# A two-layer transformer step on one core: pooling masks as matrix products, 39 expert slots for 40, and a reordered adapter and quantization

## The chip, the core and the metric

The kernel runs on one core of a Trainium2 chip. TensorE (PE) multiplies matrices into PSUM, VectorE (DVE) and ScalarE (ACT) work element by element, GpSimd (POOL) and SyncE (SP) here mostly issue transfers. Each engine runs its own instructions in order, and semaphores join them. The metric is the time of one execution on the device in microseconds, the median of three runs.

## The reference, cut to what matters

```python
x = x + attn0(cond0(x))                  # gated traces, then a scan attention
x = x + moe(pool(x))                     # masked attention pooling, then 8 experts, top 2, and a shared one
x = x + attn1(adapter(x))                # an adapter for each sequence, quantized causal attention
x = x + float8_matmul(category(x))       # a weight matrix for each sequence

def pool(h):                             # one of three masks for each sequence
    scores = tanh(h @ W1 + b1) @ v
    mask = where(kind == 0, l <= j, where(kind == 1, l >= j, l != j))
    p = softmax(where(mask, scores[:, None, :], -1e30))
    return (p @ h) / mask.sum(-1)

def adapter(h):
    y = h + relu(h @ Wd[id] + bd[id]) @ Wu[id] + bu[id]
    return layernorm(y) * g[id] + b[id]

def bitlinear(x, w, g):                  # for q, k, v and the output
    y = g * (x * rsqrt(mean(x * x) + 1e-6))
    s = 127 / clip(max(abs(y)), 1e-5)
    return (round(y * s) / s) @ ternary(w).T
```

The input is 8 sequences of 256 tokens with 256 channels, float32.

## The kernel before

The tokens are cut into four tiles of 512 (two sequences each). Two tiles make a pair, and all stages but the experts' handle a pair as two streams, u = 0 and 1: stream 0 lives in `arena`, stream 1 in `expert_w`, and each has four PSUM banks (`s.bank(0..3)`). The order on each engine is written out by hand: each engine has its own function for a stage, which loops over the streams, waits for a signal (`wait_ge`), and gives another. The helper `step` records an instruction, gives its signal and, unless `wait=False`, waits on the same engine for its end.

There are three stages:

1. For each of two pairs, `condition`, `scan_attention` and `pool_prompt` (written out twice), then `route` picks two experts for each token.
2. The shared expert over three tiles, while VectorE sorts the tokens and POOL scatters their rows into slots of 128 rows by expert (`slot_in_dram`). `SLOTS` is 2 * 16 + 8 = 40: 4096 rows, with every expert's last slot perhaps partly filled. The loop over slots is a pipeline: in one step for slot k TensorE makes the two up products of k (`slot_up`), turns the gates of k-1 (`slot_turn_g`, L1993), turns the rows of k+1 (`slot_turn`) and makes the down product of k-1. After the loop comes a peeled step for slot 39. Then the shared expert's fourth tile, beside which POOL gathers the slots' results.
3. A loop over the two pairs: `picked` sums the two experts' rows, `adapter`, `attention`, `last_ffn`.

**Pooling** (`pool_prompt`). TensorE makes the hidden scores, ScalarE their tanh, TensorE the product with `v_col` (L1903), the same in all partitions. `pool_mask` holds three masks in bf16 (0 or -1e30) for two blocks of 128 query rows; `s.sm(600 + 3 * b + k)` is 1 for the kind of the sequence and 0 for the others. VectorE adds the three masks by these factors (L1342, six instructions a stream) and takes the maximum (L1344); ScalarE takes the exponentials (L858); VectorE scales them by the counts (L1347 to L1350), and TensorE turns them (L1911).

**Adapter.** On TensorE, all for one stream and then for the other: turn the picked rows (L2021), wait for VectorE to add x (`x2_whole`, L1520), the narrow product (up to `pe_bottle`), a product of one row of ones with the bias (L2031), x itself through the identity (L2035), and the wide product (L2039) after ScalarE's Relu (L904). Then VectorE takes the statistics of both streams, ScalarE their roots (L908), and VectorE normalizes (L1530) and applies g and b (L1537).

**Attention's quantization.** ScalarE squares the rows (`mean_square`, L913, L914), VectorE takes reciprocals (L1584). For g = 0, 1, 2 (Q, K, V) `to_integers` multiplies by the gain's row (L1546), takes the largest magnitude (L1549), makes the scales in four small steps (from L1553), multiplies by them (L1565) and rounds (L1014) to `int_rows`. TensorE turns the integers (L2046), ScalarE copies them out (L924), TensorE multiplies by the ternary weights, and VectorE multiplies by a scale that came through a diagonal (L1577) and a product with ones (L2062): L1595 for Q, L1603 for K. The same helper with g = 3 quantizes the heads' output, after ScalarE's second mean square (into `scaled_in` as scratch) and the reciprocals of L1667.

## Time and profile before

| | |
|---|---|
| median of three runs | 1346.42 us (1345.52 to 1346.81) |
| profiled execution | 1344.91 us, span 1343.0 us |
| granted TensorE clock, mean | 0.861 of 2.4 GHz |
| TensorE / VectorE / ScalarE busy | 1031.3 / 797.3 / 473.4 us |
| chain that ended last | TensorE 58%, VectorE 25%, issue 10%, ScalarE 5% |
| pooling, pair 0 and pair 1 | 237 to 290, 503 to 555 |
| slot loop | 620 to 862 |
| last stage, pair 0 and pair 1 | 885 to 1112, 1114 to 1343 |

The times in the last lines are microseconds from the start of the span. Busy time is not the time in which an engine sets the end; the chain says that, followed back from the last instruction. A "releaser" is what an instruction waited for last. Two equal instructions on VectorE that don't depend on each other overlap by a tenth of a microsecond, so the distance of their starts is less than their duration.

### The profile page before, as it was taken

To read this page: it belongs to the slowest core of one execution; us is meant where nothing else is said; L and a number is where in the kernel's file an instruction comes from. 1 tells how busy PE (TensorE), PEld (TensorE's weight loads), DVE (VectorE), ACT (ScalarE), POOL (GpSimd) and SP (SyncE) were. 2 spreads that over 40 slices of the span, in tenths; PEclk is the share of its full clock that TensorE was granted. 3 is DMA by queue.
4 is the path that set the end of the run, shared out by engine and by line. 5 is a ranking of instruction groups with operands and counts; after the bars stand their busy time and mean duration, and the time that the engine had idled before them with its cause. 6 is when DMAs were issued, how large, how long until landed. Compare 5 with 4: busy or idle time off the path is not lost.

```text
span 1343.0 us, 16428 instructions
## 1 busy us (share of the span) xinstructions
PE 1031.3 (77%) x5274; PEld 614.1 (46%) x5287; DVE 797.3 (59%) x1502; ACT 473.4 (35%) x804; POOL 68.9 (5%) x77
## 2 busy tenths in 40 slices
PE   3996775699967856997999999972599656259945
PEld 1682322366822323643666666541267434136633
DVE  4765996645459975332322332237967573887866
ACT  1314773322147833201222222202257711216751
POOL 0000000000000000071000000152000000000000
PEclk9997887789977877998999999976789976578977
DMA  6000000151320002072111111264000001000000
GB/s 239 1 1 1 0 1 0 63 180 40 142 94 0 1 1 79 16 296 84 43 47 47 43 45 45 88 186 124 3 1 2 1 23 43 0 1 2 2 1 32
DMA packets 37418, 67.68 MB, mean 50 GB/s; under 512 B 7481, under 2 KB 28002, under 8 KB 35810
## 3 DMA queue, kind: packets, MB, share of 16 engines
q1 hardware_dynamic: 27794, 45.27, 10.2%
q0 software_dynamic: 3792, 16.26, 3.2%
q10 hardware_dynamic: 5760, 5.25, 1.2%
q8 instruction: 39, 0.64, 0.2%
q14 instruction: 33, 0.27, 0.1%
HBM read 44.73 MB, written 22.02 MB: 50 GB/s over the span
## 4 chain that ended last, share of the span: by engine, by line
PE 58%; DVE 25%; issue 10%; ACT 5%; SPq 1%; DVEq 0%; DMA 0%; ACTq 0%
PE psum L1740 37%; PE psum L1793 4%; PE psum L2090 3%; PE psum L2102 3%; DVE expert_w L1210 2%; DVE arena L1210 2%; PE psum L1970 2%; PE psum L2120 1%; PE psum L1993 1%; SPq L537 1%; PE psum L2083 1%; ACT expert_w L943 1%; DVE arena L1296 1%; DVE expert_w L1296 1%; PE psum L1978 1%
## 5 line engine op out<-in xcount | busy, mean ns | idle before, releaser
L1740 PE MATMUL psum<-expert_w,arena 128*128 x640 | 221.7, 489 | 4.0 <-DVE arena L1500 2.3
L1740 PEld LDWEIGHTS psum<-expert_w,arena 128*128 128x128 f32 x640 | 116.0, 191 | 53.3 <-issue 45.2
L1491 DVE SCALAR_TENSOR_TENSOR arena<-arena,psum 128x512 f32<-128x512 f32 x40 | 27.5, 687 | 132.3 <-ACT arena L885 132.3
L2046 PE MATMUL psum<-ident_b,arena 128*128 128x128 bf16 x64 | 8.2, 308 | 99.2 <-DVE arena L1014 76.4
L1740 PE MATMUL psum<-arena,w_in 128*128 128x512 f32 (+1 forms) x72 | 51.7, 865 | 12.5 <-DVE arena L1284 12.5
L895 ACT ACTIVATE arena<-psum 128x256 f32<-128x256 f32 x40 | 15.3, 383 | 121.7 <-PE psum L1740 121.7
L2046 PEld LDWEIGHTS psum<-ident_b,arena 128*128 128x128 bf16 x64 | 6.2, 139 | 102.3 <-DVE arena L1014 77.7
L1740 PE MATMUL psum<-arena,expert_w 128*128 128x512 f32 (+1 forms) x112 | 44.5, 560 | 7.0 <-DVE arena L1678 3.9
L885 ACT ACTIVATE arena<-psum 128x512 f32<-128x512 f32 x40 | 23.9, 597 | 70.2 <-PE psum L1740 70.2
L1210 DVE SCALAR_TENSOR_TENSOR arena<-zpad_a,vecs,arena 128x512 f32<-128x512 f32 (+1 forms) x54 | 37.1, 738 | 18.4 <-ACT zpad_a L796 18.4
L1495 DVE SCALAR_TENSOR_TENSOR arena<-arena,psum 128x512 f32<-128x512 f32 x40 | 27.5, 687 | 33.3 <-PE psum L1740 33.3
L1740 PE MATMUL psum<-expert_w 128*128 128x256 f32 (+1 forms) x144 | 39.8, 428 | 4.1 <-DVE expert_w L1520 2.7
L1210 DVE SCALAR_TENSOR_TENSOR expert_w<-zpad_b,vecs,expert_w 128x512 f32<-128x512 f32 (+1 forms) x54 | 36.8, 739 | 9.3 <-ACT zpad_b L796 9.3
L1618 DVE TENSOR_REDUCE small_a<-psum 128x4 f32<-128x1024 f32 (+1 forms) x24 | 29.4, 1224 | 18.8 <-PE psum L2090 17.9
L1618 DVE TENSOR_REDUCE small_b<-psum 128x4 f32<-128x1024 f32 (+1 forms) x24 | 29.4, 1224 | 17.4 <-PE psum L2090 16.5
L1740 PEld LDWEIGHTS psum<-arena,w_in 128*128 128x128 f32 (+1 forms) x72 | 16.4, 246 | 44.8 <-issue 27.1
L1740 PEld LDWEIGHTS psum<-arena,expert_w 128*128 128x128 f32 x112 | 24.3, 221 | 26.0 <-issue 23.6
L1740 PE MATMUL psum<-expert_w,w_in 128*128 128x512 f32 (+1 forms) x72 | 36.1, 633 | 0.0
L1740 PEld LDWEIGHTS psum<-expert_w 128*128 128x128 f32 x144 | 27.0, 190 | 14.5 <-issue 8.4
L1470 DVE SCALAR_TENSOR_TENSOR arena<-arena,psum 128x512 f32<-128x512 f32 x16 | 11.0, 687 | 37.5 <-ACT arena L879 37.5
L943 ACT ACTIVATE arena<-psum,small_a 128x256 f32<-128x256 f32 x64 | 30.3, 474 | 4.7 <-ACT arena L951 2.3
L943 ACT ACTIVATE expert_w<-psum,small_b 128x256 f32<-128x256 f32 x64 | 30.3, 474 | 4.2 <-ACT expert_w L951 2.7
(551 smaller groups left out, 2212.1 us busy)
## 6 DMA issues: line engine op xcount, KB each, us to landing
expert_w<-in_expert_w POOLq DMA_DIRECT2D x5, 1536.0 KB, 13.3
expert_w<-in_expert_w SPq DMA_DIRECT2D x4, 1536.0 KB, 13.5
slot_in_scratch<-expert_w SPq DMA_DIRECT2D x1, 5120.0 KB, 19.1
arena<-slot_in_scratch SPq DMA_DIRECT2D x40, 128.0 KB, 2.0
slot_out_scratch<-arena ACTq DMA_DIRECT2D x40, 128.0 KB, 1.7
expert_w<-x_scratch SPq DMA_DIRECT2D x4, 512.0 KB, 5.4
expert_w<-in_cat_w SPq DMA_DIRECT2D x8, 256.0 KB, 3.7
x_scratch<-arena SPq DMA_DIRECT2D x3, 512.0 KB, 5.4
```

Source lines behind the costliest of these rows:

```text
L885: a(slot_h[q], psum[:, q, :], ACT.Tanh, scale=0.5).then_inc(slot_tanh.sem, 1)
L943: step(t, a(s.probs[bank][:, cols], s.bank(bank)[:, cols], ACT.Exp, bias=s.sm(320 + g.at + bank * g.per + j, 1)), probs_ready if end else ...
L1210: return step(t, v.scalar_tensor_tensor(acc, s.zpad[0:p, which, :, j:j + S], col("conv_k", TAPS * chunk + j, p), acc, ALU.mult, ALU.add), ...
L1296: step(t, v.tensor_tensor_scan(total[:, tokens], one.broadcast_to([P, S]), part[:, tokens], 0.0, ALU.mult, ALU.add), sums_ready if end els ...
L1491: v.scalar_tensor_tensor(slot_h[q], slot_h[q], 1.0, psum[:, q, :], ALU.add, ALU.mult) \
L1495: v.scalar_tensor_tensor(slot_g[q], slot_h[q], 0.5, psum[:, 2 + q, :], ALU.mult, ALU.mult) \
L1618: step(t, v.tensor_reduce(out=s.sm(320 + g.at, 2 * g.per), in_=s.bank(0, 2).rearrange("p a (j k) -> p (a j) k", j=g.per), axis=AX.X, op=AL ...
L1740: ins = mm(dst, lhs, rhs, start=k == 0, stop=k == len(pairs) - 1)
L1793: ins = mm(s.bank(c)[:, k * P:(k + 1) * P], s.scaled[d % 2][:, k, c * P:(c + 1) * P], powers[:, d, :], start=d == 0 and k == 0, stop=d == ...
L1970: ins = mm(psum[:, bank, :], down_weight(m, c), g_buf[:, m, :], start=m == 0, stop=m == FC - 1, skip_group_check=True)
L2090: ins = mm(s.bank(bank)[:, j * g.width:(j + 1) * g.width], s.q_t[lanes, four, g.s * P:(g.s + 1) * P], s.k_t[lanes, four, g.b * S:g.b * S + ...
L2102: ins = nc.tensor.transpose(streams[bank].bank(2)[:, k * P:(k + 1) * P], s.probs[bank][:, k * P:(k + 1) * P], w["ident"][:, :])
```

## The change

In pooling, VectorE makes six small tiles for each stream: the identity times the factor of a kind (`kinds`, bf16). TensorE multiplies each with its mask into PSUM and adds the scores on top, twice, once for each sequence's two blocks; the maximum and the exponentials read PSUM, and the masked adds are gone.

The 40th slot can't hold a row, since 8 partly filled slots leave room for at most 39 in all: the peeled step goes, and the last slot's output too. Its rows are still loaded and turned in the loop.

In the adapter, the bias is added by ScalarE to a copy of x (`xb`, four instructions a stream) in place of the one-row products; TensorE's order is turn 0, narrow 0, turn 1, wide 0, narrow 1, wide 1; VectorE finishes stream 0 before it takes the statistics of stream 1, with gains and biases of both sequences in one instruction each.

In the quantization, the products with the gain's row stand ahead of the reciprocals. K's and V's products and scales are made one after the other, ScalarE multiplies by the scale and adds the rounding constant (`scaled`), and VectorE subtracts the constant (`rounded`). V's gain products for both streams lie ahead of K's rounding. ScalarE's second mean square has a scratch of its own. The diff, cut to its core (the change also moves signal counts, and the waits for the last slot):

```diff
-                self.masked = unit(3, 2).rearrange("p (g l) -> p g l", g=4)
+                self.kinds = unit(3).bitcast(BF16)[:, 0:BT * 3 * P].rearrange("p (b k n) -> p b k n", b=BT, k=3)
...
+                self.quant = [self.scaled_in, rows(17), self.scaled_in, self.scaled_in]
+                self.xb = chunks(11, 2)
...
-                        step(t, a(s.pool_w[:, g, :], s.masked[:, g, :], ACT.Exp, bias=s.sm(8 + g, 1),
+                        scores = s.bank(g // 2)[:, (g % 2) * S:(g % 2 + 1) * S]
+                        step(t, a(s.pool_w[:, g, :], scores, ACT.Exp, bias=s.sm(8 + g, 1),
                                   accum_out=s.sm(12 + g, 1)), pool_exp if g == 3 else None)
...
                 for u, s in enumerate(streams):
+                    act.wait_ge(x2_whole.sem, x2_whole.at(t, 1, u))
+                    act.wait_ge(own_in[u].sem, own_in[u].at(t, 6 * BT * 16))
+                    for b in range(BT):
+                        for c in range(DC):
+                            step(t, a(s.xb[:, c, b * S:(b + 1) * S], s.x[:, c, b * S:(b + 1) * S], ACT.Identity,
+                                      bias=s.adapt_bu[:, b, c:c + 1]), xb_ready if (b, c) == (BT - 1, DC - 1) else None)
...
+                def scaled(g):
+                    at = (212, 220)[g - 1]
+                    for u, s in enumerate(streams):
+                        act.wait_ge(quant_asked.sem, quant_asked.at(t, g, u))
+                        for k in range(NS):
+                            row = s.quant[g][:, k, :]
+                            step(t, a(row, row, ACT.Identity, bias=col("magic"), scale=s.sm(at + k, 1)),
+                                 quant_scaled if k == NS - 1 else None)
...
+                    if g == 0:
+                        scaled(1)
+                        scaled(2)
...
-                    mean_square(t, s, s.head_out, s.scaled_in, rms_in)
+                    mean_square(t, s, s.head_out, s.rows(13), rms_in)
...
-            slot_tanh_of(SLOT_PAIRS - 1, 1)
             slot_out_of(SLOT_PAIRS - 1, 0)
-            slot_out_of(SLOT_PAIRS - 1, 1)
...
+                        for k in range(3):
+                            end = (b, k) == (BT - 1, 2)
+                            step(t, v.tensor_scalar(s.kinds[:, b, k, :], ident_b[:, :], s.sm(600 + 3 * b + k, 1), None, ALU.mult),
+                                 kinds_ready if end else None, wait=end)
...
                     dve.wait_ge(pe_score.sem, pe_score.at(t, 1, u))
-                    done = [None, None]
-                    for k in range(3):
-                        for b in range(BT):
-                            dst = s.masked[:, 2 * b:2 * b + 2, :]
-                            if k:
-                                dve.wait_ge(*done[b])
-                            src = dst if k else s.bank(1)[:, b * S:(b + 1) * S][:, None, :].broadcast_to([P, 2, S])
-                            done[b] = step(t, v.scalar_tensor_tensor(dst, pool_mask[:, k, :, :], s.sm(600 + 3 * b + k, 1), src,
-                                                                     ALU.mult, ALU.add), wait=k == 2 and b == 1)
-                    step(t, v.tensor_reduce(out=s.sm(8, 4), in_=s.masked, axis=AX.X, op=ALU.max, negate=True), score_max)
+                    step(t, v.tensor_reduce(out=s.sm(8, 4), in_=s.bank(0, 2).rearrange("p b (j l) -> p (b j) l", j=2),
+                                            axis=AX.X, op=ALU.max, negate=True), score_max)
...
                     dve.wait_ge(pe_adapt.sem, pe_adapt.at(t, 1, u))
                     row_stats(t, s, s.token_banks(1), adapt_stats)
-                for u, s in enumerate(streams):
                     dve.wait_ge(adapt_std.sem, adapt_std.at(t, 1, u))
                     step(t, v.reciprocal(s.sm(4, NS), s.sm(0, NS)))
                     for k in range(NS):
...
+                    mine = s.attn_in.rearrange("p (b k) d -> p b k d", b=BT)
                     for k, op in ((0, ALU.mult), (1, ALU.add)):
-                        for b in range(BT):
-                            mine = s.attn_in[:, 2 * b:2 * b + 2, :]
-                            row = s.adapt_rows[:, k, b, :][:, None, :].broadcast_to([P, 2, D])
-                            step(t, v.tensor_tensor(mine, mine, row, op), adapt_ready if (b, k) == (1, 1) else None)
...
+                        row = s.adapt_rows[:, k, :, :][:, :, None, :].broadcast_to([P, BT, 2, D])
+                        step(t, v.tensor_tensor(mine, mine, row, op), adapt_ready if k else None)
...
+            def root_means(t, k):
+                for u, s in enumerate(streams):
+                    dve.wait_ge(rms_in.sem, rms_in.at(t, k, u))
+                    step(t, v.reciprocal(s.sm(208, NS), s.sm(204, NS)))
...
-                    done[u] = step(t, v.tensor_tensor(s.scaled_in, rows(s), row, ALU.mult), wait=False)
+                    done[u] = step(t, v.tensor_tensor(s.quant[g], rows(s), row, ALU.mult), wait=False)
...
+            def scales(t, at, inv, done, asked=None):
...
-                    done[u] = step(t, v.tensor_tensor(s.sm(212, NS), s.sm(212, NS), s.sm(208, NS), ALU.mult), wait=False)
+                    done[u] = step(t, v.tensor_tensor(s.sm(inv, NS), s.sm(inv, NS), s.sm(208, NS), ALU.mult), asked, wait=False)
+                return done
...
+            def to_integers(t, g, rows, dst, at):
+                done = products(t, g, rows, 212)
+                root_means(t, 1 if g == 0 else 2)
+                scales(t, at, 212, done)
...
-                    if g in (1, 2):
-                        dve.wait_ge(pe_int_t.sem, pe_int_t.at(t, g, u))
                     step(t, round_to_even(dst(s), s.scaled_in), int_ready)
...
+            def rounded(t, g):
+                for u, s in enumerate(streams):
+                    dve.wait_ge(quant_scaled.sem, quant_scaled.at(t, g, u))
+                    dve.wait_ge(pe_int_t.sem, pe_int_t.at(t, g, u))
+                    step(t, v.tensor_scalar(s.int_rows, s.quant[g], MAGIC, None, ALU.subtract), int_ready)
...
                 dve.wait_ge(g_rows_in.sem, 16)
-                for u, s in enumerate(streams):
-                    dve.wait_ge(rms_in.sem, rms_in.at(t, 1, u))
-                    step(t, v.reciprocal(s.sm(208, NS), s.sm(204, NS)))
-                for g in range(3):
-                    to_integers(t, g, lambda s: s.attn_in, lambda s: s.int_rows, 224 + 4 * g)
-                    for u, s in enumerate(streams):
...
+                to_integers(t, 0, lambda s: s.attn_in, lambda s: s.int_rows, 224)
+                for u, s in enumerate(streams):
+                    step(t, v.tensor_scalar(s.sm(216, NS), s.sm(224, NS), qk_scale[:, 0:1], None, ALU.mult))
+                    diagonals(t, s, 216, diag_ready)
+                for u in (0, 1):
+                    dve.wait_ge(out_stored[u].sem, out_stored[u].at(t, 0))
+                scales(t, 228, 212, products(t, 1, lambda s: s.attn_in, 212), quant_asked)
+                scales(t, 232, 220, products(t, 2, lambda s: s.attn_in, 220), quant_asked)
+                rounded(t, 1)
+                for u, s in enumerate(streams):
+                    dve.wait_ge(pe_scale.sem, pe_scale.at(t, 1, u))
+                    diagonals(t, s, 228, diag_ready)
+                    dve.wait_ge(pe_q.sem, pe_q.at(t, 1, u))
+                    dve.wait_ge(scale_ready.sem, scale_ready.at(t, 1, u))
+                    step(t, v.tensor_tensor(s.q_t, s.bank(0, 4), s.qk_scale_b[:, None, :].broadcast_to([P, 4, T]),
+                                            ALU.mult), q_ready)
+                rounded(t, 2)
+                for u, s in enumerate(streams):
+                    step(t, v.tensor_scalar(s.sm(232, NS), s.sm(232, NS), w_scale[:, 2:3], None, ALU.mult))
...
                     dve.wait_ge(pe_k.sem, pe_k.at(t, 1, u))
-                    dve.wait_ge(out_stored[u].sem, out_stored[u].at(t, 0))
                     step(t, v.tensor_tensor(s.k_t, s.bank(0, 4), s.qk_scale_b[:, None, :].broadcast_to([P, 4, T]), ALU.mult),
...
-                for u, s in enumerate(streams):
-                    dve.wait_ge(rms_in.sem, rms_in.at(t, 2, u))
-                    step(t, v.reciprocal(s.sm(208, NS), s.sm(204, NS)))
                 to_integers(t, 3, lambda s: s.head_out, lambda s: s.y_rows, 236)
...
-            slot_gate(SLOT_PAIRS - 1, 1)
...
                 for u, s in enumerate(streams):
+                    pe.wait_ge(kinds_ready.sem, kinds_ready.at(t, 1, u))
                     pe.wait_ge(score_hid.sem, score_hid.at(t, 1, u))
-                    mm(s.bank(1), w["v_col"][:, 0:1].broadcast_to([HID, P]), s.score_h, start=True, stop=True) \
-                        .then_inc(pe_score.sem, 1)
+                    for b in range(BT):
+                        for k in range(3):
+                            mm(s.bank(b), s.kinds[:, b, k, :], pool_mask[:, k, :, :].rearrange("p j l -> p (j l)"),
+                               start=k == 0, stop=False, skip_group_check=True)
+                    for b in range(BT):
+                        rows = s.score_h[:, b * S:(b + 1) * S][:, None, :].broadcast_to([HID, 2, S])
+                        ins = mm(s.bank(b).rearrange("p (j l) -> p j l", j=2), w["v_col"][:, 0:1].broadcast_to([HID, P]), rows,
+                                 start=False, stop=True, skip_group_check=True)
+                    ins.then_inc(pe_score.sem, 1)
...
                         pe.wait_ge(ready.sem, ready.at(t, m - 1))
+                    if (j, m) == (3, 0):
+                        pe.wait_ge(slot_t_ready.sem, slot_t_ready.at(SLOT_PAIRS, 0))
                     if (j, m) == (3, 1):
-                        pe.wait_ge(slot_out_ready.sem, slot_out_ready.at(SLOT_PAIRS, 0))
+                        pe.wait_ge(slot_out_ready.sem, slot_out_ready.at(SLOT_PAIRS - 1, 1))
                     add_up(psum[:, 5 + n % 2, :], [(up_weight(1, c, m), x[:, c, :]) for c in range(DC)]) \
...
+                def picked_turned(u, s):
                     pe.wait_ge(picked_sum.sem, picked_sum.at(t, 1, u))
...
                     ins.then_inc(pe_picked_t.sem, 1)
+                def narrow(u, s):
                     pe.wait_ge(x2_whole.sem, x2_whole.at(t, 1, u))
                     pe.wait_ge(own_in[u].sem, own_in[u].at(t, 6 * BT * 16))
                     for b in range(BT):
                         tokens = slice(b * S, (b + 1) * S)
                         ins = add_up(s.bank(0)[:, tokens], [(s.adapt_down[:, b, c, :], s.x[:, c, tokens]) for c in range(DC)])
                     ins.then_inc(pe_bottle.sem, 1)
-                    for b in range(BT):
-                        mm(s.bank(1 + b).rearrange("p (k d) -> p k d", k=2), w["ones"][0:1, 0:1].broadcast_to([1, P]),
-                           s.adapt_bu[:, b, :][:, None, :].broadcast_to([1, 2, D]), start=True, stop=False, skip_group_check=True)
+                def wide(u, s):
+                    pe.wait_ge(xb_ready.sem, xb_ready.at(t, 1, u))
                     for k in range(NS):
                         for c in range(DC):
-                            mm(s.token_banks(1)[:, k, c * P:(c + 1) * P], s.x[:, c, k * P:(k + 1) * P], w["ident"][:, :],
-                               start=False, stop=False, skip_group_check=True)
+                            mm(s.token_banks(1)[:, k, c * P:(c + 1) * P], s.xb[:, c, k * P:(k + 1) * P], w["ident"][:, :],
+                               start=(k % 2, c) == (0, 0), stop=False, skip_group_check=True)
                     pe.wait_ge(bottle_ready.sem, bottle_ready.at(t, 1, u))
                     for k in range(NS):
                         ins = mm(s.token_banks(1)[:, k, :], s.bottle[:, k * P:(k + 1) * P], s.adapt_up[:, k // 2, :],
                                  start=False, stop=True, skip_group_check=True)
                     ins.then_inc(pe_adapt.sem, 1)
+                picked_turned(0, streams[0])
+                narrow(0, streams[0])
+                picked_turned(1, streams[1])
+                wide(0, streams[0])
+                narrow(1, streams[1])
+                wide(1, streams[1])
...
                     slot_step(i, k)
-            slot_step(SLOT_PAIRS - 1, 1, last=True)
-            slot_turn_g(SLOT_PAIRS - 1, 1)
-            slot_down(SLOT_PAIRS - 1, 1)
+            slot_turn_g(SLOT_PAIRS - 1, 0)
+            slot_down(SLOT_PAIRS - 1, 0)
```

## Rows read from the trace of the kernel before

**Rows 1.** Timeline, pooling, pair 0 (start, duration in us; brackets: idle before, releaser)
```profile
248.84 1.12 PE L1903 MATMUL psum<-arena,v_col 64*128 64x512 f32 x2
...
250.07 1.41 DVE L1342 SCALAR_TENSOR_TENSOR arena<-pool_mask,small_a,psum 128x512 f32<-128x512 bf16 x2 [1.94 <-PE psum L1903]
...
254.16 1.22 DVE L1344 TENSOR_REDUCE small_a<-arena 128x4 f32<-128x1024 f32 x1
...
255.48 0.51 ACT L858 ACTIVATE arena<-arena,small_a 128x256 f32<-128x256 f32 x1 [5.62 <-DVE small_a L1344]
...
260.76 0.16 DVE L1347 TENSOR_TENSOR small_a<-small_a 128x4 f32<-128x4 f32 x1
...
262.37 1.97 PE L1911 MATMUL psum<-ident,arena 128*128 128x128 f32 x8 [11.34 <-DVE arena L1350]
...
265.04 1.97 PE L1911 MATMUL psum<-ident,expert_w 128*128 128x128 f32 x8 [0.70 <-DVE expert_w L1350]
```

**Rows 2.** Timeline, slot loop, turns of the gates, slots 37 and 38
```profile
848.30 0.60 PE L1993 MATMUL psum<-ident,arena 128*128 128x128 f32 x4
...
854.12 0.60 PE L1993 MATMUL psum<-ident,arena 128*128 128x128 f32 x4
```

**Rows 3.** Timeline, front of the last stage, pair 0
```profile
895.48 3.78 PE L2031 MATMUL psum<-expert_w,ones 1*128 1x512 f32 x4
...
899.19 3.78 PE L2035 MATMUL psum<-ident,arena 128*128 128x128 f32 x16
...
902.76 2.61 PE L2039 MATMUL psum<-expert_w,arena 128*128 128x256 f32 x8
...
906.35 1.22 DVE L1520 TENSOR_TENSOR expert_w<-expert_w,psum 128x1024 f32<-128x1024 f32 x1 [11.73 <-issue]
...
909.54 1.98 PE L2031 MATMUL psum<-expert_w,ones 1*128 1x512 f32 x4
...
915.27 1.42 DVE L1146 BATCH_NORM_STATS2 small_b<-psum 128x6 f32<-128x256 f32 x4 [5.74 <-PE psum L2039]
...
917.36 1.90 DVE L1530 TENSOR_SCALAR arena<-psum,small_a 128x256 f32<-128x256 f32 x4
```

**Rows 4.** Timeline, quantization of Q, K and V, pair 0
```profile
929.89 0.18 DVE L1584 RECIPROCAL small_b<-small_b 128x4 f32<-128x4 f32 x1 [2.28 <-ACT small_b L914]
...
934.64 0.15 DVE L1553 TENSOR_TENSOR small_a<-small_a 128x4 f32<-128x4 f32 x1
...
941.67 1.23 DVE L1546 TENSOR_TENSOR arena<-arena,expert_w 128x1024 f32<-128x1024 f32 x1
...
945.33 0.60 ACT L929 ACTIVATE expert_w<-psum 128x512 f32<-128x512 f32 x1
...
950.96 0.87 DVE L1577 TENSOR_SCALAR arena<-ident,small_a 128x128 f32<-128x128 f32 x4
...
957.42 1.22 DVE L1546 TENSOR_TENSOR arena<-arena,expert_w 128x1024 f32<-128x1024 f32 x1
...
960.46 1.89 PE L1740 MATMUL psum<-arena,tern_qk 128*128 128x512 bf16 x8 [0.80 <-ACT arena L929]
...
967.69 2.29 DVE L1603 TENSOR_TENSOR arena<-psum,arena 128x2048 f32<-128x2048 f32 x1
```

**Rows 5.** Timeline, end of the heads, pair 0
```profile
1063.93 0.42 DVE L1646 TENSOR_TENSOR expert_w<-psum,small_b 128x256 f32<-128x256 f32 x1
...
1069.87 0.18 DVE L1667 RECIPROCAL small_b<-small_b 128x4 f32<-128x4 f32 x1 [2.31 <-ACT small_b L914]
```

**Rows 6.** Groups by line, ScalarE: count | busy us, mean ns | idle before
```profile
L913 ACT ACTIVATE arena<-arena 128x256 f32<-128x256 f32 x16 | 6.7, 416 | 11.5 <-DVE arena L1537 9.7 <-DVE arena L1646 1.4
...
L816 ACT ACTIVATE expert_w<-expert_w,vecs,theta_turns 128x512 f32<-128x512 f32 x8 | 6.5, 814 | 20.4 <-DVE expert_w L1210 20.4
```

**Rows 7.** Window, attention steps: length, busy PE, PEld, DVE, ACT, POOL, clock, DMA
```profile
974.00:1062.00 88.00, 83.31 (x915) 58.70 (x916) 63.06 (x78) 59.10 (x105) 0.00 (x0) 0.93 0.01 2
```

54 lines of the change are left out of this document (25 added, 29 removed).

## The prediction

> **What bounds the kernel now.** I read the page's chain of what ended last first: TensorE holds more than half of it, VectorE a quarter, and the work is handed back and forth. The edits lie in three places, so I then read the timeline there, for who ends last:
>
> - In pooling [rows 1] VectorE works without a break from 250.07 (six masked adds and a maximum for each stream), while TensorE idles 11.34 us. It starts the transposes of stream 0 at 262.37, those of stream 1 at 265.04.
> - In the slot loop [rows 2] TensorE is full: one slot each 854.12 - 848.30 = 5.82 us.
> - At the front of the last stage [rows 3] VectorE is idle for 11.73 us before 906.35. It waits for the transposes of stream 1, which stand behind stream 0's whole adapter in TensorE's order. TensorE sets the end up to 915.27, VectorE from there.
> - In the quantization [rows 4] VectorE waits 2.28 us for ScalarE's mean squares before 929.89, then is full to 972.4 (967.69 and two multiplications of 2.33). TensorE starts K's product at 960.46, so it has some 5 us to spare.
> - Before the output projection [rows 5] VectorE ends the heads at 1064.35 and can start the fourth quantization only at 1070.08, after ScalarE's squares.
>
> Each of these rows except the slots' stands for two, one for each pair of tiles, with the same distances within 0.2 us. So each sum but the slots' counts twice.
>
> **The slot.** The peeled last step goes, with two up products, a turn and a down product. The transposes of slot 39's rows stay (0.2 of a period, from the loop's shape). The last turn of slot 38 inherits slot 39's exposed copy. The gain is 5.82 - 0.2 = **5.6 us**; nothing lies beside it. The gathers on POOL's queue and SP's loads start from the stored slots and move along.
>
> **Pooling.** VectorE loses 24 masked adds, of which one stream's six take 254.16 - 250.07 = 4.09 us. It gains as many scalings of a 128x128 tile; the diagonals' are of that shape in float (rows 4, 950.96: 0.87 for four), so the 12 of a pair take at most 2.7 us. They lie before the scores are in, where VectorE only counts and waits; without that cover they would cost those 2.7. TensorE gains per stream six bf16 products of 512 columns (eight take 1.9 us in rows 4) and a second float product (1.1 in rows 1): 2.2 us later for stream 0, 3.1 more for stream 1. Followed through: scores at 252.3 and 255.4; a maximum 1.25, so stream 1's ends at 256.65; four exponentials with their read-outs 2.5; reciprocal and scaling 262.37 - 260.76 = 1.6. Stream 0 reaches its transposes at 258.3 and stream 1 at 256.65 + 2.55 + 1.6 = 260.8, instead of 262.37 and 265.04. The gain is 4.2 a pair, **8.4 us**. The other bound is the clock: at 1.2 GHz a stream's block takes 6.0 us, stream 1's scores arrive at 261.2 and the pair loses 1.6. The float product of rows 1 ran at 2.4 GHz, and the mask products follow without a break, so I take the upper end. The two groups of transposes then have 3 us of idle TensorE ahead of them instead of 11. They took 1.97 us each, at the lower level; at the higher they give back 2.0 a pair, otherwise nothing. I take 0.4 a pair, **0.8 us**.
>
> **Front of the last stage.** Stream 0's narrow product ends at 895.48. The transposes of stream 1 come next (2.0 at the lower clock), so its sum on VectorE is done at 898.9, not 907.6. Stream 0's identities (3.5, from 899.19 to 902.76 in rows 3) and wide products (2.6) end near 903.6. The one-row bias products, 3.7 us for stream 0 and 1.9 for stream 1, are gone. ScalarE's four bias additions per stream (0.51 and a gap each, 2.2) lie beside the narrow product; without that cover they would be on the path. Stream 1 then runs narrow to 905.4 and the rest to 909.1, against 915.27. VectorE's order changes too: stream 0's root stands in ScalarE's queue behind stream 1's Relu and a table load, and is in at 908.3. Stream 0 then takes 0.2 + 2.0 + 2.5 (two joined products of 1.22) to 913.1, stream 1's statistics 1.9, its root, now exposed, 0.4, and again 4.7: 920.2. Before, this ended at 927.4, so the gain is 7.2. Behind ScalarE's new wait for stream 1's statistics stands stream 0's mean square; the two end at 917.9 and 922.7. The products with g (934.64 - 929.89 - 0.22 = 4.53) now stand ahead of the wait for them and end at 924.7, so the 2.28 us of waiting are gone as well. From there the steps are the same: **9.5 us** by the diagonals.
>
> **Quantization.** I carry on from 941.67, now 932.2. Products and scales of K and V take 2 x (4.53 + 0.87), to 943.0. ScalarE is free of its copies (945.33 + 0.6 in rows 4) at 936.5, and is asked at 937.5 and 942.9. One scaled Identity of 256 columns I price at 0.60: 0.416 for the plain one [rows 6], and twice the 0.09 that the one pointer of the exponential adds [rows 1]. A stream takes 2.5: K's are done at 940.0 and 942.6, V's at 945.5 and 948.0. VectorE rounds K's (1.5) to 944.5. Diagonals and Q, 957.42 - 950.96 = 6.46, end at 950.9. V's rounding, with the wait for K's transposes of stream 1, and two small scalings end at 953.4. K's product is out 960.46 + 1.9 - 957.42 = 4.9 after Q, at 955.9. So VectorE waits 2.5 us; this is what is late next. Its two multiplications end at 960.5 against 972.4: **11.8 a pair** with the front's 9.5. Four multiplications (4.56) leave VectorE and half of that comes back as the wait.
>
> The Trainium skill (ScalarE: Activation LUTs, Rules for kernel authors) sends multiplications and additions to VectorE and not to ScalarE. By that rule the four would stay, and the pair would gain 9.5. The rows bear out its ratio, 10 us of ScalarE for 4.56 of VectorE, but also show ScalarE idle there.
>
> **Fourth quantization.** The products start at 1064.35, beside the squares, whose scratch is now another tile, and end at 1068.9, ahead of the squares at 1069.87. The rest starts at 1070.1 instead of 1074.6: **4.5 a pair**, all of it under ScalarE's 5.5 us; without that cover, nothing.
>
> **Sum.** 5.6 + 8.4 + 0.8 + 2 x (11.8 + 4.5) = 47.4 us. The profiled execution took 1344.9 (span 1343.0), 1.5 below the median of 1346.4. The median goes to 1299.0.
>
> **Rivals.**
> - The mask products run at the lower clock: pooling loses 3.2 in place of its 9.2, and the time is 1311. For it speaks that the transposes after it ran at that level; against it the float product's row. Chance 0.12.
> - ScalarE becomes the bound of the quantization. At 0.81 each, the price of the 512-column form [rows 6], K would be 0.6 late. With a table load of 1.3 us ahead of each group it would be up to 3 a pair: 1300 to 1305. Against it: the same function behind the first stage's root has no load of its own at its line. Chance 0.08.
> - The rule above as a mechanism, the work on ScalarE buying nothing since K's product is then late anyway: only 9.5 in place of 11.8, 1303.6. K's product at the lower clock, 1.7 later, looks the same: 1302.4. Chance 0.07.
> - The clock stays up. Attention's 88 us at 0.93 [rows 7] hold some 12 us at the lower level, worth up to 6; with the transposes' 2.0 the time is 1291 to 1294. Chance 0.09.
> - The wrong side: the clock falls in those same attention steps, because TensorE comes to them from busier work. At 1.2 GHz they take nearly twice as long, so above 48 of their 175 us in the lower level the whole gain is eaten: 1350. Against it, in all rows the slow stretches follow idle time. Chance 0.02.
> - Each edit's place ends on another wait and nothing moves. Chance 0.01.
>
> **Numbers.** The forecast itself, 1295 to 1304, has 0.61. The range of 1291 to 1311 takes in both clock bounds and leaves out some 0.15. A difference of 0.2% (2.7 us) is about what a measurement of this kernel can tell from none. Faster 0.97, same 0.01, slower 0.02.
>
> **What would show it.** In pooling the maximum starts 2 us after the old mask did and the transposes of both streams come 4 us earlier relative to the scores. At the front, VectorE's idle time before stream 1's sum falls from 11.7 to 3 us. Rounding K never waits for ScalarE, and VectorE waits 2 to 3 us for K's product. The fourth products start beside the squares. I am wrong if TensorE's mask block takes 6 us a stream, if table loads stand between ScalarE's scaled groups, or if the wait for K is above 5 us.

## The result, and the profile after

| | before | after |
|---|---|---|
| median | 1346.07 us (1345.52 to 1346.81, four runs) | 1290.44 us (1289.69 to 1291.93, four runs) |
| profiled execution, span | 1343.0 us | 1288.6 us |
| mean granted TensorE clock | 0.861 | 0.878 |

The ratio is 0.9588, interval 0.9571 to 0.9604: 55.6 us faster, where 47.4 were forecast, and the time lies just below the lower end of the stated range (1291). The profiled execution of the kernel before (1344.91) lay 1.2 us below its median, so the spans of the two traces differ by 54.4 us, 7.0 more than forecast. One execution of the slots' kernel further down took 3136.89 us, against 1327.23 to 1332.57 in its five others, and is left out of its median. The page after, its span, the clock in 40 slices and the chain that ended last:

```profile
span 1288.6 us, 16483 instructions
...
PEclk9998787889987878899899999997679975678987
...
PE 60%; DVE 26%; issue 7%; ACT 5%; SPq 2%; DVEq 0%; DMA 0%; ACTq 0%
```

To find where the 54.4 us of the spans came from, I lined up the same instruction in both traces at a dozen places and took the difference of its starts. Each row below is the change of that difference from one place to the next (minus is time gained). "Front" is the stretch from the first addition of x to the diagonals that carry Q's scales, and "attention steps" the one from K's multiplication to the end of the heads.

| stretch | forecast | pair 0 | pair 1 |
|---|---|---|---|
| start to the first pooling | 0 | +2.7 | |
| pooling, to its first transposes | -4.2 a pair | -3.86 | -3.86 |
| all else from there to the slot loop (clock bonus) | -0.8 in all | -2.2 in all | |
| slot loop (first to last turn of gates) | -5.6 | -5.60 | |
| shared expert's last tile, to the front | 0 | +0.1 | |
| front: x's addition of stream 0 to Q's diagonals | -9.5 a pair | -12.58 | -12.11 |
| from there to K's multiplication | -2.3 a pair | -1.91 | -1.93 |
| attention steps | 0 | -1.63 | 0.00 |
| fourth quantization | -4.5 a pair | -4.44 | -4.42 |
| output projection, last products, store | 0 | -0.9 | -1.7 |

**Pooling after**, which answers to [rows 1] (timeline, pair 0; start, duration):

```profile
251.51 1.47 PE L1940 MATMUL psum<-pool_mask,arena 128*128 128x512 bf16 x6
...
252.91 1.98 PE L1944 MATMUL psum<-arena,v_col 64*128 64x512 f32 x4
...
255.00 1.22 DVE L1368 TENSOR_REDUCE small_a<-psum 128x4 f32<-128x1024 f32 x1 [1.99 <-PE psum L1944]
...
256.22 1.98 PE L1944 MATMUL psum<-expert_w,v_col 64*128 64x512 f32 x4
...
258.31 1.23 DVE L1368 TENSOR_REDUCE small_b<-psum 128x4 f32<-128x1024 f32 x1 [2.09 <-PE psum L1944]
...
261.18 1.16 PE L1953 MATMUL psum<-ident,arena 128*128 128x128 f32 x8 [2.98 <-DVE arena L1375]
```

The mask products take 1.47 us a stream and the scores 1.98, at 2.4 GHz as in the forecast's upper bound. VectorE's maximum starts at 255.00, and ScalarE's exponentials behind it take 0.47 us each, against 0.51. Against the scores, stream 0's transposes come 3.86 us earlier; TensorE idles 2.98 us ahead of them, not 11.34, and they take 1.16 us instead of 1.97.

**Front after**, which answers to [rows 3]:

```profile
875.47 1.97 PE L2063 MATMUL psum<-ident,expert_w 128*128 128x128 f32 x8 [5.34 <-DVE expert_w L1540]
...
879.00 3.77 PE L1774 MATMUL psum<-arena,expert_w 128*128 128x256 f32 x8 [1.56 <-DVE arena L1544]
...
882.57 1.40 PE L2063 MATMUL psum<-ident,w_in 128*128 128x128 f32 x8
...
883.80 1.95 PE L2079 MATMUL psum<-ident,arena 128*128 128x128 f32 x16
884.06 1.22 DVE L1544 TENSOR_TENSOR expert_w<-expert_w,psum 128x1024 f32<-128x1024 f32 x1 [2.22 <-issue]
...
885.59 1.89 PE L2083 MATMUL psum<-expert_w,arena 128*128 128x256 f32 x8
...
891.94 0.18 DVE L1551 RECIPROCAL small_a<-small_a 128x4 f32<-128x4 f32 x1 [2.58 <-ACT small_a L924]
...
896.79 1.42 DVE L1173 BATCH_NORM_STATS2 small_b<-psum 128x6 f32<-128x256 f32 x4
...
899.12 0.18 DVE L1551 RECIPROCAL small_b<-small_b 128x4 f32<-128x4 f32 x1 [0.49 <-ACT small_b L924]
```

The addition of x of stream 1 (884.06) waits 2.22 us, where it waited 11.73. The transposes of stream 1 take 1.40, the identities 1.95 and the wide products 1.89. The forecast had taken 2.0, 3.5 and 2.6 for them from the rows of before. Together that is 4.9 us (882.57 to 887.48) where the forecast had 8.1. So stream 0's root is in at 891.94; carried over by the 12.77 us by which this stretch starts earlier, the forecast had it at 895.5.

**Quantization after**, which answers to [rows 4], and **the fourth**, which answers to [rows 5]:

```profile
921.86 2.50 ACT L942 ACTIVATE arena<-arena,vecs,small_a 128x256 f32<-128x256 f32 x4 [1.29 <-DVE small_a L1590]
...
924.47 2.50 ACT L942 ACTIVATE expert_w<-expert_w,vecs,small_b 128x256 f32<-128x256 f32 x4
...
927.22 2.50 ACT L942 ACTIVATE arena<-arena,vecs,small_a 128x256 f32<-128x256 f32 x4 [0.25 <-DVE small_a L1590]
927.31 0.69 DVE L1609 TENSOR_SCALAR arena<-arena 128x1024 bf16<-128x1024 f32 x1
...
940.43 2.29 DVE L1641 TENSOR_TENSOR arena<-psum,arena 128x2048 f32<-128x2048 f32 x1 [2.57 <-PE psum L1774]
```

```profile
1034.72 0.42 ACT L929 ACTIVATE arena<-arena 128x256 f32<-128x256 f32 x1 [0.72 <-DVE arena L1684]
...
1035.51 1.22 DVE L1571 TENSOR_TENSOR arena<-arena,expert_w 128x1024 f32<-128x1024 f32 x1
...
1040.99 0.18 DVE L1564 RECIPROCAL small_b<-small_b 128x4 f32<-128x4 f32 x1 [0.78 <-ACT small_b L930]
```

One scaled Identity takes 0.60 us and four with their gaps 2.50, both as forecast. K's are done at 926.97, and rounding starts at 927.31 without waiting for them; VectorE waits 2.57 us for K's product (forecast 2.5). There is no table load among the groups. In the fourth quantization the products start at 1035.51 beside ScalarE's squares (from 1034.72), and VectorE's wait for them is down to 0.78.

### The profile page after: what moved, and what is told of

Same layout as the page of the kernel before. It is cut to its first block, busy times and chain, and to the rows that moved or that the text cites. A ratio compares the mean times of both kernels' runs of the same rounds, so it can differ in the third digit from the quotient of the medians.

```text
span 1288.6 us, 16483 instructions
## 1 busy us (share of the span) xinstructions
PE 1012.8 (79%) x5282; PEld 603.3 (47%) x5283; DVE 773.7 (60%) x1484; ACT 499.0 (39%) x849; POOL 68.9 (5%) x77
## 4 chain that ended last, share of the span: by engine, by line
PE 60%; DVE 26%; issue 7%; ACT 5%; SPq 2%; DVEq 0%; DMA 0%; ACTq 0%
PE psum L1774 38%; PE psum L1827 4%; PE psum L2141 3%; PE psum L2153 3%; DVE expert_w L1237 3%; DVE arena L1237 2%; PE psum L2014 2%; SPq L546 1%; PE psum L2171 1%; PE psum L2037 1%; PE psum L2134 1%; DVE arena L1323 1%; ACT expert_w L972 1%; DVE expert_w L1323 1%; PE psum L2022 1%
## 5 line engine op out<-in xcount | busy, mean ns | idle before, releaser
L1774 PE MATMUL psum<-expert_w,arena 128*128 x624 | 216.4, 490 | 4.2 <-DVE arena L1525 2.3
L1774 PEld LDWEIGHTS psum<-expert_w,arena 128*128 128x128 f32 x624 | 113.0, 191 | 51.9 <-issue 43.9
L895 ACT ACTIVATE arena<-psum 128x512 f32<-128x512 f32 x39 | 23.3, 598 | 68.9 <-PE psum L1774 68.9
L1774 PEld LDWEIGHTS psum<-arena,w_in 128*128 128x128 f32 (+1 forms) x72 | 16.1, 244 | 45.3 <-issue 23.1
L889 ACT ACTIVATE arena<-psum 128x512 f32<-128x512 f32 x16 | 9.6, 597 | 60.7 <-PE psum L1774 60.7
## 6 DMA issues: line engine op xcount, KB each, us to landing
expert_w<-in_expert_w POOLq DMA_DIRECT2D x5, 1536.0 KB, 13.2
```

The lines of the kernel that those rows point to most:

```text
L895: a(slot_h[q], psum[:, q, :], ACT.Tanh, scale=0.5).then_inc(slot_tanh.sem, 1)
L1774: ins = mm(dst, lhs, rhs, start=k == 0, stop=k == len(pairs) - 1)
```

## The experiments

All fourteen kernels below, one of them twice, were measured in four groups, each with its own runs of the kernel before, whose median was 1343.8 to 1345.6 in them and 1346.07 beside the changed kernel. The ratios are taken within a group. A difference of two medians from different groups can be off by these 2 us, so small effects are read from the starts in the traces.

The question is why the front came out some 3 us a pair shorter than forecast. The explanation under test, which the expectations call the theory, is that TensorE's clock came up earlier there, so that the same products ran at 2.4 GHz and not at 1.2.

**One part alone.** Four kernels, each the kernel before with one part of the change; the diffs are the parts of the diff above.

39 slots:

> The kernel before with 39 slots for 40 and nothing else. By the prediction's term the peeled step is 5.6 us and nothing lies beside it: 1340.8. By the rival that the change's excess gain comes from here (transfers and gathers that now start earlier and stop colliding with the shared expert's fourth tile) it would be 8 to 9: 1338.

Measured: 1330.51 (ratio 0.9895, 0.9876 to 0.9914), 13.2 us against 1343.76 and below both expectations.

Pooling masks:

> The kernel before with the pooling masks on TensorE and nothing else. The chain of the steps gives 4.1 a pair, 8.2, whatever the clock does; the transposes and the routing behind them come out 0 to 3 us a pair shorter if the clock stays up there, so 1335 to 1338. If the masked block ran at the lower clock it would be 1349. If the gain of a pair here is above 5 in both pairs, the excess of the whole change comes from pooling and not from the last stage.

Measured: 1336.25 (0.9934, 0.9918 to 0.9950), 7.5 us; -3.86 at the transposes of each pair.

Adapter:

> The kernel before with the adapter's part alone: bias on ScalarE, TensorE's new order, VectorE's new order with joined products. By the durations that the prediction took from before (identities 3.5, wide products 2.6, the second transposes 2.0 us) it gains 7.2 a pair: 1332. By the theory that the clock comes up earlier in this stretch, these three take 5.0 instead of 8.1 and it gains 10.3 to 10.8 a pair: 1325. If it gives 7.2 only, the excess comes from the quantization.

Measured: 1323.14 (0.9852, 0.9836 to 0.9868), 20.6 us; -10.2 a pair between the addition of x and Q's diagonals.

Quantization:

> The kernel before with the quantization's part alone: gain products ahead of the reciprocals, K's and V's multiplications on ScalarE, the second mean square's own scratch. By the prediction's terms 2.3 for the wait, 2.3 for the multiplications and 4.5 for the fourth, 9.1 a pair: 1328. If the excess of the whole change lies in these terms it gains 12 a pair: 1322.

Measured: 1318.02 (0.9800, 0.9784 to 0.9815), 25.7 us. By the starts in its trace the three terms are 2.18, 2.24 and 4.45 in pair 0 and 2.17, 1.94 and 4.41 in pair 1, 17.4 in all against 18.2 forecast. The time lies below both expectations: the other 8 us came from places that this kernel doesn't touch: attention steps, the front of pair 1, the last products.

The parts add up to 67 us and the whole change gives 55.6. The slots' kernel shows what kind of gain is counted here without belonging to an edit: its slot loop gains the 5.60 of the forecast, and then the adapter's front, which is that of the kernel before, comes out 4.0 us shorter in pair 0 and 3.6 in pair 1. Timeline of the slots' kernel, front, pair 0:

```profile
885.75 3.78 PE L1740 MATMUL psum<-arena,expert_w 128*128 128x256 f32 x8 [1.56 <-DVE arena L1521]
...
889.46 2.18 PE L2032 MATMUL psum<-expert_w,ones 1*128 1x512 f32 x4
...
891.57 2.05 PE L2036 MATMUL psum<-ident,arena 128*128 128x128 f32 x16
...
893.46 1.89 PE L2040 MATMUL psum<-expert_w,arena 128*128 128x256 f32 x8
...
895.18 1.04 PE L2022 MATMUL psum<-ident,w_in 128*128 128x128 f32 x8
896.32 1.22 DVE L1521 TENSOR_TENSOR expert_w<-expert_w,psum 128x1024 f32<-128x1024 f32 x1 [7.72 <-issue]
```

Against [rows 3]: the one-row products take 2.18 in place of 3.78, the identities 2.05 in place of 3.78, the wide products 1.89 in place of 2.61. The instructions of this stretch are the same, and so is the idle time ahead of its first transposes (5.35 us, against 5.40). So in this kernel the clock comes up sooner although the edit doesn't touch the stretch.

**Undoing one part.** Four kernels, the changed one with one part taken back.

```diff
                 narrow(0, streams[0])
+                wide(0, streams[0])
                 picked_turned(1, streams[1])
-                wide(0, streams[0])
                 narrow(1, streams[1])
```

> The changed kernel with TensorE's old order in the adapter (stream 0 whole, then stream 1), the bias still on ScalarE. Stream 0's root waits in ScalarE's queue behind stream 1's Relu, whose product comes some 2 us later: 2 to 3 us a pair, 1294 to 1296 against 1290.4. If the new order is also what brings the clock up in the front, another 3 a pair are lost: about 1301. If the order buys nothing: 1290.

Measured: 1290.63 (0.9595, 0.9583 to 0.9608). In the trace stream 0's root comes 1.8 us later in its front in pair 0, as expected; the attention steps behind it are 1.4 shorter. In pair 1 it is 1.7 later, of which 1.5 comes back. The whole shows nothing. The expectation's rival, that the new order is what brings the clock up, is out: in the old order stream 0's identities stand right behind the narrow product, and they are near 1.95 us in both pairs (2.29 and 2.32). Timeline, pair 0:

```profile
882.60 2.29 PE L2079 MATMUL psum<-ident,arena 128*128 128x128 f32 x16
```

The one-row products back, `xb` gone:

```diff
-                    pe.wait_ge(xb_ready.sem, xb_ready.at(t, 1, u))
+                    for b in range(BT):
+                        mm(s.bank(1 + b).rearrange("p (k d) -> p k d", k=2), w["ones"][0:1, 0:1].broadcast_to([1, P]),
+                           s.adapt_bu[:, b, :][:, None, :].broadcast_to([1, 2, D]), start=True, stop=False, skip_group_check=True)
```

> The changed kernel with the bias again as one-row products, TensorE's new order kept. At 2.4 GHz they are 1.9 us a stream, of which stream 0's lie on the path to the root: 1294 to 1295. If the one-row products are what kept the clock at 1.2 GHz for so long in the kernel before, the identities and wide products behind them fall back as well: 5 a pair, 1300.

Measured: 1301.30 (0.9688, 0.9671 to 0.9705), its five executions from 1296.6 to 1305.5. That is near the expectation's second case (1300), in which these products also keep the clock down. The trace is that of the fastest execution (1296.6); in it stream 0's root comes 2.6 us later in pair 0's front and 3.5 in pair 1's, which is more than the products' own 1.9. Timeline, stream 1 in pair 0, and stream 0 in pair 1:

```profile
889.45 1.98 PE L2071 MATMUL psum<-expert_w,ones 1*128 1x512 f32 x4
...
891.36 2.89 PE L2075 MATMUL psum<-ident,expert_w 128*128 128x128 f32 x16
```

```profile
1091.15 1.98 PE L2071 MATMUL psum<-expert_w,ones 1*128 1x512 f32 x4
...
1093.06 3.18 PE L2075 MATMUL psum<-ident,arena 128*128 128x128 f32 x16
...
1096.03 2.46 PE L2079 MATMUL psum<-expert_w,arena 128*128 128x256 f32 x8
```

Both times the one-row products run at 2.4 GHz and the identities straight behind them partly at 1.2, where they take 1.95 in the changed kernel. In the two other groups of this trace the identities stay at 2.05. The other traces point the same way. Five kernels have the one-row products in their old place and nothing added on TensorE (before, slots, pooling, quantization, and the two stores below). Of their ten fronts six have stream 0's identities at 3.78 us, one at 2.61 and three at 2.05. Five have no one-row products and nothing added (the change, the adapter alone, and the change with order, scales or scratch undone), and in all ten fronts these identities take 1.95 to 2.32. So the record points to a part of the front's extra gain as the edit's own, by way of the clock. How much one such group costs, no run settles: it depends on the moment too, as the three fronts at 2.05 show.

Multiplications of K and V on VectorE:

```diff
-                    if g == 0:
-                        scaled(1)
-                        scaled(2)
...
             def rounded(t, g):
+                    done[u] = step(t, v.tensor_tensor(s.quant[g], s.quant[g], s.sm((212, 220)[g - 1], NS)[:, :, None].broadcast_to([P, NS, D]),
+                                                     ALU.mult), wait=False)
```

> The changed kernel with K's and V's multiplications by the scale back on VectorE. By the prediction's term ScalarE buys 2.3 a pair, since half of 4.56 comes back as the wait for K's product: 1295. By the rival that it buys nothing: 1290. If all of 4.56 counts: 1299.5.

Measured: 1288.15 (0.9584, 0.9570 to 0.9598). Its trace, VectorE's steps up to K's multiplication:

```profile
934.58 1.22 DVE L1606 TENSOR_TENSOR arena<-arena,small_a 128x1024 f32<-128x1024 f32 x1
...
935.72 1.22 DVE L1606 TENSOR_TENSOR expert_w<-expert_w,small_b 128x1024 f32<-128x1024 f32 x1
...
939.47 2.29 DVE L1643 TENSOR_TENSOR arena<-psum,arena 128x2048 f32<-128x2048 f32 x1 [0.51 <-PE psum L1776]
```

The two multiplications of V are back, and the wait for K's product has gone from 2.57 to 0.51 us. K's multiplication comes 2.2 us later than in the changed kernel, counted from Q's diagonals, and 1.9 in pair 1, against the 2.3 of the forecast. The attention steps then run 1.4 us shorter, and the whole isn't slower.

The old scratch for the second mean square, products behind it:

```diff
-                    mean_square(t, s, s.head_out, s.rows(13), rms_in)
+                    mean_square(t, s, s.head_out, s.scaled_in, rms_in)
```

> The changed kernel with the second mean square's scratch in the old tile, and so the fourth products behind the squares again. By the prediction's term 4.5 a pair: 1299.4. If the products beside the squares were slowed by them, less: 1296.

Measured: 1300.57 (0.9676, 0.9651 to 0.9701), 10.1 slower, where 9 were expected. The trace loses the 4.44 of pair 0 to the hundredth.

**Moving the front in time.**

```diff
             def picked(t):
+                for _ in range(2):
+                    step(t, v.memset(streams[0].adapt_y, 0.0))
```

> The kernel before with two stores of 128x1024 zeros on VectorE (some 0.9 us each) ahead of the picked rows, and nothing else: the front starts 1.9 us later in each pair. If the clock is a matter of luck in time, the stretch between the two additions of x, 15.94 us before, comes out up to 4 us shorter or as long, with nothing in it changed, and the whole time is anything from 8 less to 4 more. If the stretch's length belongs to its work, it stays within 0.3 and the time is 3.7 more.

Measured: 1342.70 (0.9983, 0.9972 to 0.9994): with some 4.5 us of added work it is 2.9 us faster than the kernel before. Its front, pair 0:

```profile
893.30 3.65 PE L1741 MATMUL psum<-arena,expert_w 128*128 128x256 f32 x8 [1.57 <-DVE arena L1521]
...
896.89 1.98 PE L2032 MATMUL psum<-expert_w,ones 1*128 1x512 f32 x4
...
898.80 2.61 PE L2036 MATMUL psum<-ident,arena 128*128 128x128 f32 x16
...
901.20 3.05 PE L2040 MATMUL psum<-expert_w,arena 128*128 128x256 f32 x8
...
904.08 1.04 PE L2022 MATMUL psum<-ident,w_in 128*128 128x128 f32 x8
905.21 1.22 DVE L1521 TENSOR_TENSOR expert_w<-expert_w,psum 128x1024 f32<-128x1024 f32 x1 [9.07 <-issue]
```

The stores lengthen the idle time ahead of stream 0's first transposes from 5.40 to 7.68 us. The stretch between the two additions of x, behind it, is 2.68 us shorter in pair 0 and 0.53 longer in pair 1. The clock was up at 896.89 already (one-row products 1.98), fell again and came back (identities 2.61, wide products 3.05), while TensorE worked without a break. Over all kernels that have the old front and nothing added on TensorE, the same instructions take anything from 11.8 to 16.1 us between the two additions.

**Holding the clock up.** A helper on TensorE writes products that nobody reads:

```diff
+            def fill(bank, n):
+                for _ in range(n):
+                    mm(bank, ident_b[:, :], causal_a[:, :], start=True, stop=True, skip_group_check=True)
             def adapter(t):
+                fill(streams[1].bank(0), 20)
                 picked_turned(0, streams[0])
+                fill(streams[1].bank(0), 6)
                 narrow(0, streams[0])
```

In the kernel before, at the same two places:

> The kernel before with 20 idle-time products (identity times the causal mask, bf16, 512 columns, into a bank that nothing reads) ahead of stream 0's transposes in the adapter, and 6 ahead of its narrow product. Nothing else changes. If what my front term missed is the clock, TensorE now runs transposes, narrow product, bias products and identities at 2.4 GHz in place of 1.2: 0.9 + 1.9 + 1.9 + 1.8 + 0.7 us, 7 a pair, 14 in all, about 1330. If the clock there doesn't follow what TensorE did before, nothing is gained, and what the products stand in the way costs up to 1 a pair: 1344 to 1348.

Measured: 1330.74 (0.9887, 0.9870 to 0.9904), 14.8 us faster.

```profile
884.03 4.48 PE L2017 MATMUL psum<-causal_a,ident_b 128*128 128x512 bf16 x20
...
889.60 1.09 PE L2027 MATMUL psum<-ident,expert_w 128*128 128x128 f32 x8 [1.09 <-DVE expert_w L1516]
...
892.25 1.99 PE L1740 MATMUL psum<-arena,expert_w 128*128 128x256 f32 x8 [0.26 <-DVE arena L1520]
...
894.17 1.98 PE L2039 MATMUL psum<-expert_w,ones 1*128 1x512 f32 x4
...
896.08 2.05 PE L2043 MATMUL psum<-ident,arena 128*128 128x128 f32 x16
...
897.96 1.89 PE L2047 MATMUL psum<-expert_w,arena 128*128 128x256 f32 x8
...
900.82 1.22 DVE L1520 TENSOR_TENSOR expert_w<-expert_w,psum 128x1024 f32<-128x1024 f32 x1 [5.65 <-issue]
```

The 20 added products fill 4.5 us of what was idle time, and from there every group of pair 0's front runs at 2.4 GHz, the one-row products and what follows them too. In pair 1 a part of the narrow product is still slow (2.67 us). Up to Q's diagonals this makes the old front 7.0 us shorter in pair 0, counted from the last turn of gates, and 5.1 in pair 1, counted from the fourth quantization's diagonals of pair 0.

In the changed kernel, first at these two places, then at all:

> The changed kernel with the same added products at the same two places. What is left at 1.2 GHz there is the first transposes (1.97), the narrow product (3.77) and part of the second transposes (1.40): 3.1 a pair, so 1284 against 1290.4; less than the kernel before gains by the same edit, since the change has already got 3 of those 7. If the clock was not the cause, no gain: 1290 to 1292.

Measured: 1285.41 (0.9563, 0.9550 to 0.9576). That is 5.0 us by the medians and 3.4 by the ratios, and the two intervals touch. In the trace the front, from the first step of `picked` to Q's diagonals, is 1.8 and 1.9 us shorter, not 3.1. So it is less than in the kernel before, as the theory has it, but also less than forecast.

```diff
                         integers_t(s, s.int_rows).then_inc(pe_int_t.sem, 1)
+                        if (g, u) == (2, 0):
+                            fill(s.bank(3), 6)
...
                     logits(0, u, s)
+                fill(streams[1].bank(3), 8)
...
                     heads_rows(NM - 1, u, s)
+                fill(streams[0].bank(0), 42)
...
                 for u, s in enumerate(streams):
+                    fill(streams[1].bank(0), 12 if u == 0 else 15)
                     pe.wait_ge(f8_ready.sem, f8_ready.at(t, 1, u))
```

> The changed kernel with added products at every idle stretch of TensorE in the last stage whose banks are free: as in the one before, and 6 between V's transposes, 8 ahead of the first probabilities, 42 ahead of the fourth transposes, 12 and 15 ahead of the two last products. By the clock theory 3.1 + 1.6 (attention steps, and this in every run, so that the differences between the runs there vanish) + 2 to 3 (output projection and last products) a pair: 1275 to 1279. If the clock doesn't answer: 1290 to 1294.

Measured: 1274.20 (0.9491, 0.9473 to 0.9508), and 1276.99 (0.9498, 0.9485 to 0.9511) the second time. This beats both kernels: against the changed one it gives 16.2 and 13.5 us by the medians, and 13.0 and 12.1 by the ratios. The attention steps show it best. One window each, from K's first multiplication to the same product at the end of the heads (length, busy PE, PEld, DVE, ACT, POOL, clock), for before, after and this kernel:

```profile
967.69:1063.09 95.40, 86.79 (x938) 61.45 (x942) 67.91 (x82) 61.23 (x107) 0.00 (x0) 0.91 0.01 2
```

```profile
940.43:1034.20 93.77, 86.67 (x949) 60.13 (x948) 67.92 (x81) 61.26 (x107) 0.00 (x0) 0.95 0.01 2
```

```profile
934.57:1024.72 90.15, 85.70 (x963) 58.27 (x962) 67.90 (x81) 61.27 (x107) 0.00 (x0) 1.00 0.01 2
```

DVE and ACT do the same work in all three. The length follows the clock: 95.40 us at 0.91, 93.77 at 0.95, 90.15 at 1.00. In the second run of this kernel and in the two below, these steps of pair 0 are again 5.25 us shorter than before, to the hundredth. Pair 1's take the same time as pair 0's there, so the differences between pairs and between executions are gone.

**What was still open**, and the two undone kernels once more with the added products:

> The changed kernel with added products at all its idle stretches once more, as the base of the two beside it: 1274, as the first time.

> The same with K's and V's multiplications by the scale back on VectorE. If they are worth the 2 us a pair that the trace shows at K's multiplication and only the clock hid it, 4 more than the base: 1278. If they are worth nothing, the base: 1274.

> The same with TensorE's old order in the adapter. If the order is worth the 1.8 us a pair that the trace shows at stream 0's root, 3.6 more than the base: 1278. If it is worth nothing, the base: 1274.

Measured: base 1276.99, multiplications on VectorE 1277.68 (ratio to before 0.9501, 0.9476 to 0.9525), old order 1282.05 (0.9522, 0.9504 to 0.9540). In the traces K's multiplication comes 2.2 and 1.8 us later, and stream 0's root 2.2 and 2.4, and now the attention steps give nothing of it back. The order's 4.6 us are near the 5.1 between the medians, but the intervals overlap, and its trace, that of its slowest execution, also loses 3.3 at the last products. The multiplications' 4.0 don't show in the whole: the five executions lie between 1272.0 and 1280.5, and in the trace 2.6 come back at the last products of pair 1, where the clock isn't held up throughout. So for both only the traces show the gain at its place.

## Why the prediction missed: its steps

- **The slot**, 5.6: measured 5.60. Right.
- **Pooling**, 4.2 a pair by the chain of steps: 3.86. Right, masks at 2.4 GHz included. The bonus of 0.8 behind it was 2.2.
- **Front of the last stage**, 9.5 a pair: measured 12.6 and 12.1. This is the term that was mis-sized, by 5.7 us in all, and the largest part of what puts the time outside the range. The order of events and what waits for what were as forecast (stream 1's addition waits 2.22 us, the root of stream 0 is late next, and the products made ahead of the mean squares give 2.18 of 2.28 in the quantization's own kernel). Wrong was that I carried the durations of transposes, identities and wide products, 8.1 us, over from one execution in which they ran partly at 1.2 GHz, as if they belonged to the work; they took 4.9. The experiments showed that they belong to the clock: the old front loses 4 us with nothing in it changed (slots' kernel), 2.7 by being moved (the two stores), and 7.0 when TensorE is kept busy ahead of it. And the forecast took the one-row products out at their own 3.7 and 1.9 us, with nothing for the clock behind them; in all ten fronts without them the identities are at 1.95 to 2.32, with them six of ten are at 3.78. The prediction also holds that both pairs have the same distances within 0.2 us; the front, up to the diagonals, differs by 0.4 (49.18 and 48.79).
- **Quantization**, 2.3 a pair for the multiplications on ScalarE: 1.91 and 1.93 at their place, undone 2.2 and 1.9. Right in kind and 0.4 a pair too large, and so the rival by which they buy nothing is wrong in the trace. The Trainium skill (ScalarE: Activation LUTs, Rules for kernel authors) sends such multiplications to VectorE, and gives VectorE as up to about three times as fast in bf16. In float32 the rows here have 2.50 us of ScalarE for 1.22 of VectorE, and yet idle ScalarE time was worth 2 us a pair.
- **Fourth quantization**, 4.5 a pair: 4.44 and 4.42. Right.
- **The rival "the clock stays up"** (chance 0.09) was the true one in kind. I had looked for it in the attention steps and the transposes, where it gave 1.6 us and 2.2, and not in the front. The added products show what there was to have in the last stage: 12 to 16 us more.
- **The start**, 2.7 us lost before anything of the change runs, was not forecast. In the traces of the fourteen kernels the first pooling starts between 1.1 us earlier and 3.7 later than in the profiled execution before, whatever the edit; what lies behind it was not pursued. It is by luck that this loss and the unforeseen 2.6 us at the last products cancel.

The sum of the misses: 5.7 (front) + 2.6 (last products) + 1.6 (attention steps) + 0.7 (pooling and its bonus) - 2.7 (start) - 0.8 (K's multiplication) - 0.2 (fourth quantization, the shared expert's last tile) = 6.9 of the 7.0 between 47.4 and 54.4. What lies above the forecast lies in stretches where TensorE changes between its two levels; for the front and the attention steps the added products show that this is the cause, for the last products it is only argued.

## What to carry to other kernels

Before a duration on TensorE goes into a sum, look at the granted clock beside it. A row at 1.2 GHz between rows at 2.4 is a price of that execution and not of the instruction, and the sum wants both ends. Where an edit takes out work in such a stretch, it may take out the reason for the level as well, so that is a rival with a price of its own. Where the clock is not at 1.00, judge an edit by the starts of instructions just behind its place: the whole time gives small gains back, or adds to them, somewhere else. Free banks and an idle TensorE ahead of a chain of its own products are worth a try with products that nobody reads.

## What the hardware showed that I had not expected

- The level of the clock depends on more than what the engine did just before. The fronts of the kernel before and of the slots' kernel have the same products behind 5.40 and 5.35 us of idle time, and the identities took 3.78 us in one and 2.05 in the other. The Trainium skill (TensorE: Matmul & The Clock Gate, Part 1: The HAM clock gate) states that the chip's watch over the engine runs free of the kernel, so that the number of products that are still slow differs from run to run. These traces agree: the kernel with all added products, profiled twice, had a mean granted clock of 0.913 once and 0.907 the other time.
- The clock can fall in the middle of unbroken work. It did so three times in these fronts after more than 5 us without a gap on TensorE, each time within 1.5 us behind a group of one-row products (identities at 2.61, 2.89 and 3.18 us). Behind other such groups it stayed up, as in the kernel before with added products (identities 2.05).
- The Trainium skill (TensorE: Matmul & The Clock Gate, Why this matters for your kernels) advises against idle gaps between bursts of products. The runs agree: filling them gave 14.8 us in the kernel before at two places a pair, and 12 to 16 in the changed one at all.
- ScalarE's time for 256 columns grows with the operands given by pointer: 0.42 us for the square without one, 0.51 for the Identity with a bias, 0.60 with a bias and a scale.
